# A scan-and-experts kernel: dt of blocks 8 to 15 spread by matmuls instead of loaded

### What does this kernel compute?

```python
# scan layer (x_conv has 128 channels, 16 states each; h0 = 0)
dt = softplus(x_conv @ W_dt + b_dt)
A_bar = exp(dt[..., None] * A);  B_bar = dt[..., None] * B[:, None, :]
h = A_bar * h + B_bar * x[..., None]
y = (h * C[:, None, :]).sum(-1)
t = t + (y * silu(x_gate)) @ W_out + b_out
# experts
w, idx = top2(softmax(t @ Wr + br)); xn = (t - mean) * rsqrt(var + 1e-5)
y_e = gelu((xn * g_e + b_e) @ W1_e + b1_e) @ W2_e + b2_e
t = t + sum over the best two of w_e / sum(w) * y_e
```

### What was edited?

Dt of blocks 8 to 15 is spread by matmuls, not loaded. For this dt (64 rows) is split in two float32r parts, stacked in `D2`: a rounded copy by ACT and the remainder by GpSimd; each selection matrix adds both parts up, in one float32r matmul for a block. The high part of the experts' input is computed a second time from PSUM in place of the cast, and the biased router logits stay in PSUM. In the head, mixing matmuls and the first group's projections are interleaved in another way, and the gate's Silu and C of group 0 come later. In the experts, the first matmuls of the second pair stand ahead of the transposes of the router weights, in place of the filling matmuls, and the broadcasts of the weights come one pair later.

```diff
-BY_PE = (12, 13, 14, 15)
-EXP_ORDER = (0, 1, 2, 3, 4, 5, 6, 7, 8, 9, 10, 12, 13, 11, 14, 15)
+BY_PE = (8, 9, 10, 11, 12, 13, 14, 15)
...
-        selD = sb("selD", [128, len(BY_PE), 128])
+        selD = sb("selD", [128, len(BY_PE), 128], f32r)
+        D2 = sb("D2", [128, T], f32r)
...
+        def pool_dlo(eng, g):
+
+            eng.wait_ge(S["dhi"], g + 1)
+            gp.tensor_tensor(D2[0:64, :], dts[64:128, g % 2, :], D2[64:128, :], ALU.subtract).then_inc(S["dlo"], 1)
...
-                gp.tensor_copy(selD[:, k, :].rearrange("p (s e) -> p s e", e=BLK),
-                               rep(ident[:, BLK * m:BLK * m + BLK], 1, ST)).then_inc(S["k_seld"], 1)
+                gp.tensor_tensor(selD[:, k, :].rearrange("p (s e) -> p s e", e=BLK), rep(ident[:, BLK * k:BLK * k + BLK], 1, ST),
+                                 rep(ident[:, BLK * m:BLK * m + BLK], 1, ST), ALU.add).then_inc(S["k_seld"], 1)
...
                 pool_slot(eng, i, p, 5)
                 weighted(2)
+                if nxt is not None:
+                    eng.wait_ge(S["cm"], SLOTS * i + 6)
+                    if prev is not None:
+                        eng.wait_ge(S["acc"], EXP * prev + 4)
+                    pool_dlo(eng, nxt)
+                    eng.wait_ge(S["dlo"], nxt + 1)
                 pool_slot(eng, i, p, 6)
...
+        def act_dhi(eng, g):
+
+            eng.wait_ge(S["dt"], g + 1)
+            since(eng, "dt_pe", len(BY_PE) * g)
+            a_.activation(D2[64:128, :], dts[64:128, g % 2, :], ACT.Copy).then_inc(S["dhi"], 1)
...
                 if nxt is not None:
                     act_c(eng, nxt, q)
-                act_decay(eng, i, 12)
+                act_decay(eng, i, 11)
                 if nxt2 is not None:
                     act_lnA1(eng, nxt2)
-                act_decay(eng, i, 13, 11)
+                act_decay(eng, i, 12, 13)
...
                     for n in range(EXP):
                         act_gelu(eng, prev, n)
-                        if n == 0:
+                        if n == 0 and nxt is not None:
+                            act_dhi(eng, nxt)
+                        if n == 1:
                             act_wt(eng, prev)
-                        if n in range(1, 5):
-                            act_wb(eng, prev, n - 1)
+                        if n in range(2, 6):
+                            act_wb(eng, prev, n - 2)
...
             act_siluz(eng, 0)
-            act_silug(eng, 0)
...
-            act_c(eng, 0, 0)
...
             act_decay(eng, 0, 0, 1)
+            act_c(eng, 0, 0, XA)
             act_lnA2(eng, 1)
             act_decay(eng, 0, 2, 3)
+            act_dhi(eng, 0)
             a_.preload_act_table_set("silu_and_others")
             act_siluz(eng, 1)
+            act_silug(eng, 0)
             act_silug(eng, 1)
...
             since(eng, "f1", EXP * KC * g)
-            v.tensor_copy(X2[0:64, :], xnt2[:, :]).then_inc(S["xh2"], 1)
+            for h in range(2):
+                q = slice(64 * h, 64 * h + 64)
+                v.tensor_tensor(X2[0:64, HW * h:HW * h + HW], P[q, XB, 0:HW], rqs[q, :], ALU.mult).then_inc(S["xh2"], 1)
...
+            biased = P[:, XC, 64:64 + 4 * EXP].rearrange("p (c e) -> p c e", e=EXP)
...
-            v.tensor_tensor(rt[:, 1], rt[:, 0], rep(rv[:, 0], 2, EXP), ALU.subtract).then_inc(S["dd"], 1)
+            v.tensor_tensor(rt[:, 1], biased, rep(rv[:, 0], 2, EXP), ALU.subtract).then_inc(S["dd"], 1)
...
-            eng.wait_ge(S["dt"], g + 1)
-            if m == 12:
+            eng.wait_ge(S["dlo"], g + 1)
+            if m == 8:
                 since(eng, "yg", g)
-            elif m == 13:
+            elif m == 9:
                 eng.wait_ge(S["sp_relu"], so_far(g, 2))
             else:
-                eng.wait_ge(S["aexp"], NBLK * g + EXP_ORDER.index(m - 2) + 1)
-            pe.matmul(P[:, (YS, XA)[m % 2], :], selD[:, m - BY_PE[0], :], dts[:, g % 2, :],
+                eng.wait_ge(S["aexp"], NBLK * g + m - 1)
+            pe.matmul(P[:, (YS, XA)[m % 2], :], selD[:, m - BY_PE[0], :], D2[:, :],
                       start=True, stop=True).then_inc(S["dt_pe"], 1)
...
-            mixed(1)
-            outputs(3)
             eng.wait_ge(S["k_misc"], 14)
             eng.wait_ge(S["res_ready"], 1)
             pe_cenA(eng, 0, XA)
+            pe_varA(eng, 0, XA)
+            mixed(1)
+            pe_projz(eng, 0)
+            outputs(3)
+            pe_dtz(eng, 0)
+            pe_projg(eng, 0)
             mixed(2)
             mixed(3)
...
                     pe_pair(eng, prev, 0)
+                    pe_f1(eng, prev, 2)
+                    pe_f1(eng, prev, 3)
                     pe_wt(eng, prev)
-                    pe_warm(eng, 3)
-                    for n in range(1, 5):
+                    pe_f2(eng, prev, 0)
+                    pe_f2(eng, prev, 1)
+                    for n in range(2, 6):
                         pe_pair(eng, prev, n)
-                        pe_wb(eng, prev, n - 1)
-                    for n in range(5, 8):
+                        pe_wb(eng, prev, n - 2)
+                    for n in range(6, 8):
                         pe_pair(eng, prev, n)
```

More of the change, by code:

```diff
@@ L58 @@
 cen1 sq1 var1 ln1 rs1 xn1 z_mm g_mm xc sg
-dtz_mm b_mm c_rep_mm sp_abs sp_exp sp_ln sp_relu cs dt u dt_out u_out dt_in0 dt_in1 dt_in2 dt_pe u_in0 u_in1 u_in2 u_in3 col0 aexp
+dtz_mm b_mm c_rep_mm sp_abs sp_exp sp_ln sp_relu cs dt u dt_out u_out dt_in0 dt_in1 dhi dlo dt_pe u_in0 u_in1 u_in2 u_in3 col0 aexp
 bm scan cm ysum
@@ L245, in sp_spread @@
         def sp_spread(sp_, g, p):
-            since(sp_, "dt_in2", 16 * (g - 1))
+            since(sp_, "dt_in1", 16 * (g - 1))
             since(sp_, "u_in3", 16 * (g - 1))
@@ L324, in step_input @@
             since(eng, "dt_out", 16 * (g - 1))
-            since(eng, "dt_pe", len(BY_PE) * (g - 1))
+            since(eng, "dlo", g - 1)
             by.tensor_tensor(dts[:, p, :], rl[:, :], sp[:, :], ALU.add).then_inc(S["dt"], 1)
@@ L353, in pool_acc @@
             gp.tensor_tensor(acc[:, p, :], prev, mes[:, e % 4, :], ALU.add).then_inc(S["acc"], 1)
+        def pool_dlo(eng, g):
+            eng.wait_ge(S["dhi"], g + 1)
+            gp.tensor_tensor(D2[0:64, :], dts[64:128, g % 2, :], D2[64:128, :], ALU.subtract).then_inc(S["dlo"], 1)
         def pool_x2(eng, g):
-            eng.wait_ge(S["xh2"], g + 1)
+            eng.wait_ge(S["xn2"], 2 * (g + 1))
+            eng.wait_ge(S["xh2"], 2 * (g + 1))
             eng.wait_ge(S["cm"], min(SLOTS * (g + 1) + 2, SLOTS * G))
@@ L445, in _ @@
             eng.wait_ge(S["res_ready"], 4)
+            pool_restart(eng, 0, 2)
             pool_restart(eng, 0, 3)
             pool_restart(eng, 0, 0)
+            eng.wait_ge(S["col0"], 3)
+            pool_dlo(eng, 0)
             def body(i, p, nxt, nxt2, prev):
@@ L456, in weighted @@
                             pool_acc(eng, prev, q, e)
+                if i == 0:
+                    eng.wait_ge(S["dlo"], 1)
                 pool_slot(eng, i, p, 0)
@@ L462, in body @@
                     step_input(eng, gp, nxt, q)
-                if i > 0:
-                    pool_restart(eng, i, 2)
                 pool_slot(eng, i, p, 1)
@@ L469, in body @@
                 pool_slot(eng, i, p, 2)
-                if i == 0:
-                    pool_restart(eng, 0, 2)
                 pool_slot(eng, i, p, 3)
@@ L530, in act_softplus, with act_c @@
             a_.activation(sp[:, :], sp[:, :], ACT.Ln, bias=onet[:, 0:1]).then_inc(S["sp_ln"], 1)
-        def act_c(eng, g, p):
+        def act_c(eng, g, p, bank=XC):
             eng.wait_ge(S["c_rep_mm"], g + 1)
             since(eng, "cm", SLOTS * (g - 1))
-            a_.activation(Cs[:, p, :], P[:, XC, :], ACT.Identity, bias=bbcol[:, 1:2]).then_inc(S["cs"], 1)
+            a_.activation(Cs[:, p, :], P[:, bank, :], ACT.Identity, bias=bbcol[:, 1:2]).then_inc(S["cs"], 1)
+        def act_dhi(eng, g):
+            eng.wait_ge(S["dt"], g + 1)
+            since(eng, "dt_pe", len(BY_PE) * g)
+            a_.activation(D2[64:128, :], dts[64:128, g % 2, :], ACT.Copy).then_inc(S["dhi"], 1)
         def act_decay(eng, g, *blocks):
@@ L609, in _ @@
             a_.activation(Aexp[:, :], P[:, 7, 192:192 + NBLK], ACT.Exp).then_inc(S["a_exp"], 1)
-            eng.wait_ge(S["ffn_g"], 1)
-            a_.activation(W1H[:, :, :], W1g[:, :, :], ACT.Copy).then_inc(S["ffn_h"], 1)
             eng.wait_ge(S["r_add"], 3)
@@ L616, in _ @@
                 a_.activation(part, part, ACT.Relu, scale=1.0 / 3.0).then_inc(S["r_ready"], 1)
+            eng.wait_ge(S["ffn_g"], 1)
+            a_.activation(W1H[:, :, :], W1g[:, :, :], ACT.Copy).then_inc(S["ffn_h"], 1)
             def body(i, p, nxt, nxt2, prev):
@@ L640, in body @@
                 act_decay(eng, i, 14, 15)
+                if prev is None:
+                    act_dhi(eng, nxt)
                 if prev is not None:
@@ L673, in _ @@
             act_lnA1(eng, 1)
-            eng.wait_ge(S["res_ready"], 4)
             act_decay(eng, 0, 0, 1)
```

(87 more changed lines are left out.)

### What does the profiler show before the change?

One profiled execution on the slowest core, in us unless ns is written; L12 is line 12 of the kernel. 1 busy time (PEld: TensorE's weight loads), 2 busy tenths in 40 slices (PEclk: granted clock), 3 DMA queues, 4 the chain that ended last, 5 costly groups with the idle time before them and its releaser, 6 DMA issues.

```text
span 433.4 us, 5426 instructions
## 1 busy us (share of the span) xinstructions
PE 349.9 (81%) x1676; PEld 187.7 (43%) x1676; DVE 344.2 (79%) x452; ACT 277.4 (64%) x450; POOL 258.1 (60%) x267
## 2 busy tenths in 40 slices
PE   0896879626589988989898899889978966996695
PEld 0672436312345435534553454345434523543452
DVE  3788346897189999999999999999989999992411
ACT  1002666915567897799679877977887767651372
POOL 8434004666337874886599478857875784583222
PEclk9996989959589999999999999999999999998899
DMA  8570069899989976998799969788986991000000
GB/s 210 169 148 2 0 166 223 222 227 225 230 199 209 222 185 138 218 224 200 170 222 206 216 157 228 188 197 189 223 194 145 232 226 30 2 0 14 0 0 12
DMA packets 22387, 67.90 MB, mean 157 GB/s; under 512 B 5052, under 2 KB 13400, under 8 KB 15448
## 3 DMA queue, kind: packets, MB, share of 16 engines
q1 hardware_dynamic: 21192, 66.73, 67.1%
q10 hardware_dynamic: 1168, 0.84, 0.8%
HBM read 62.32 MB, written 5.24 MB: 156 GB/s over the span
## 4 chain that ended last, share of the span: by engine, by line
PE 41%; DVE 20%; ACT 15%; issue 9%; DMA 6%; POOL 6%; SPq 0%; POOLq 0%; ACTq 0%; DVEq 0%
PE P L1126 10%; ACT av L553 8%; PE P L1112 6%; DMA av<-dt_scratch 5%; PE P L1113 5%; DVE hs L720 4%; DVE P L713 4%; POOL hs L341 3%; PE P L1100 2%; PE P L1160 2%; PE P L1142 2%; DVE X L761 2%; PE P L1016 2%; PE P L1023 2%; ACT L653 1%
## 5 line engine op out<-in xcount | busy, mean ns | idle before, releaser
L341 POOL TENSOR_TENSOR hs<-hs,Cs 128x1024 f32<-128x1024 f32 x64 | 151.7, 2371 | 75.3 <-DVE hs L720 75.3
L720 DVE TENSOR_TENSOR_SCAN hs<-av,P 128x1024 f32<-128x1024 f32 x64 | 146.3, 2286 | 4.8 <-POOL av L334 1.3
L591 ACT ACTIVATE hb<-P,b1c 128x512 f32<-128x512 f32 x128 | 81.3, 684 | 26.7 <-PE P L1113 24.7
L713 DVE SCALAR_TENSOR_TENSOR P<-P,bbcol,ub 128x1024 f32<-128x1024 f32 x62 | 79.7, 1286 | 1.5 <-PE P L1033 0.2
L1126 PE MATMUL P<-hb,W2s 128*64 128x256 f32 x512 | 68.8, 392 | 0.0
L553 ACT ACTIVATE av<-av,Aneg 128x510 f32<-128x510 f32 x92 | 59.6, 710 | 12.5 <-DMA av<-dt_scratch 11.5
L1112 PE MATMUL P<-X,W1H 128*128 128x512 f32 x128 | 57.2, 447 | 4.3 <-ACT av L553 3.0
L1113 PE MATMUL P<-X,W1L 128*128 128x512 f32 x128 | 51.3, 400 | 0.0
L353 POOL TENSOR_TENSOR accs<-accs,mes 128x256 f32<-128x256 f32 x56 | 41.0, 732 | 12.6 <-DVE mes L805 8.0
L1126 PEld LDWEIGHTS P<-hb,W2s 128*64 128x64 f32 x512 | 31.4, 136 | 32.4 <-issue 21.4
L805 DVE SCALAR_TENSOR_TENSOR mes<-P,cols,wbs 128x256 f32<-128x256 f32 x64 | 27.3, 468 | 19.5 <-PE P L1126 19.3
(11 more groups left out here) (186 smaller groups left out, 484.3 us busy)
## 6 DMA issues: line engine op xcount, KB each, us to landing
ub<-u_scratch SPq DMA_DIRECT2D x31, 1024.0 KB, 11.2
av<-dt_scratch SPq DMA_DIRECT2D x23, 1024.0 KB, 7.4
dt_scratch<-dts SPq DMA_DIRECT2D x7, 256.0 KB, 2.8
u_scratch<-rl SPq DMA_DIRECT2D x7, 256.0 KB, 2.8
av<-in_L_conv_Wr SPq DMA_DIRECT2D x2, 576.0 KB, 6.2
av<-in_L_conv_Wl SPq DMA_DIRECT2D x2, 576.0 KB, 7.1
res<-in_x SPq DMA_DIRECT2D x4, 256.0 KB, 4.5
hb<-in_L_ffn_W SPq DMA_DIRECT2D x2, 512.0 KB, 5.7
```

Of the source, the lines that this page charges most:

```text
L341: gp.tensor_tensor(hs[:, at, :, :], hs[:, at, :, :], rep(Cs[:, p, :], 1, 2), ALU.mult).then_inc(S["cm"], 1)
L591: a_.activation(hb[:, r % 4, :], P[:, (XA, XB)[r % 2], :], ACT.Gelu, bias=b1c[:, r:r + 1]).then_inc(S["gl"], 1)
L713: v.scalar_tensor_tensor(out=ring, in0=rep(P[:, BB, :], 1, 2), scalar=bbcol[:, 0:1], in1=ub[:, 2 * n:2 * n + 2, :], op0=ALU.add, op1=ALU.m ...
L720: v.tensor_tensor_scan(hs[:, (SLOTS * g + n) % RING].rearrange("p a t -> p (a t)"), av[:, 2 * n:2 * n + 2, :].rearrange("p a t -> p (a t)" ...
```

### How fast was the old version?

| | |
|---|---|
| median of 3 runs | 435.7 us (431.38 to 436.97) |
| profiled execution, time | 435.38 us |
| its span | 433.4 us |
| PE busy | 349.9 us (81%) |
| DVE busy | 344.2 us (79%) |
| ACT busy | 277.4 us (64%) |
| GpSimd (POOL) busy | 258.1 us (60%) |
| mean DMA rate | 157 GB/s |
| share of the chain that ended last | PE 41%, DVE 20%, ACT 15%, issue 9%, DMA 6%, POOL 6% |

### Did it help?

Change in run time: -4.1%.

The changed kernel took 416.98 us, the median of four runs (416.61 to 418.46); the kernel before, with a further run beside it, 436.34 us (431.38 to 437.28). The ratio is 0.9585, 95% interval 0.9508 to 0.9662: 19.4 us less by the medians. The two profiled executions are 16.7 us apart (spans of 433.4 and 416.7 us); what follows accounts for these 16.7 us.

A forecast was written before the change was run, and what follows sets the result against it. DVE was taken to bound mid-run, ACT close behind, and a dt load around 108 to 115 us. Gains of 6 (load), 2.5 (head), 4 (later groups) and 1 us (tail) sum to 13.5 us: 422 us, range 412 to 434 us.

The forecast's parts named there:

- The wait for the load: Around 108 to 115 us: DVE's 7.31 us idle behind ACT's wait for dt nearly all goes; 6 us counted.
- The head: Before the first scan: gate's Silu (0.69 us) and C eviction (0.67 us) leave the chain, mixing matmuls move; 2.5 us counted.
- The stretched DVE operations: Each later group: cast and router's subtraction, fed from PSUM, cost 1.4 us less; half counted, 4 us over six groups.
- The tail: At the kernel's end: a gain of 1 us.
- ACT as the bound: Extra copy and blocks 8 to 15 held until the gate: seven groups each grow 1.5 us, ending at 438 us.

### Why was the prediction right in direction, and which terms were off?

The main single cause of the measured outcome, worth close to half of it, is that ACT no longer stands still for a load of dt in group 1. Of blocks 8 to 15, whose dt is now spread by float32r matmuls, only 8 to 11 had been loaded; 12 to 15 were spread by fp32 matmuls already. In the kernel before, ACT waited 7.18 us for that load and DVE idled 7.31 us behind it; from the second scan of group 1 to the third it took 19.02 us. With the change it took 9.47 us, with the dt part of the change alone 9.92 us, and with everything but the dt part 19.32 us. With the same megabyte still moved in every group but nobody waiting for it, it took 9.47 us: the cause was the wait, not the traffic.

In kernel time the dt part alone took the kernel from 434.75 to 428.2 us, 6.5 us; put on top of all the rest it took it from 425.6 to 417.0 us, 8.6 of about 19 us. The other half is shared by the rest of the change, which alone took the kernel from 434.75 to 425.6 us, 9.2 us. Of that rest, the head and the operations fed from PSUM were each put back by themselves, which made the changed kernel 421.4 and 421.2 us long; the new order of the experts' matmuls was not.

The prediction was 422 us with 412 to 434 us, and faster by over 2% with a chance of 0.70; 417.0 us came, the direction right and the ratio 0.9585. Its sum of 13.5 us stands against 16.7 us between the profiled spans. That the sum is near is in part luck, as its terms were off in both directions:

- The wait for the load. The prediction said that nearly all of the 7.31 us that DVE idled in front of the experts' layer norm would go, and counted 6 us, the rest being kept for the wait of the new matmuls on the gate. It was right in mechanism and too small: the stretch up to the third scan of group 1 gained 9.5 us, and the rest of the group 1.15 us. The step that failed was to count only DVE's idle time ahead of the layer norm. In ACT's order the eviction of C and `rs` (the factor of the layer norm ahead of a later group's projections) also stood behind the load, and the router's logits stood behind matmuls that waited for ACT; for logits and `rs` DVE idled another 1.88 and 1.71 us in the kernel before. With the change the three waits shrank from 10.90 to 0.91 us, and ACT's wait for the new matmul behind the gate was 0.91 us. The kernel before with only the norm moved ahead of the load shows it too: the 7.3 us went, but DVE then idled 4.56 us for the logits and 3.06 us for `rs`, and the distance fell by only 3.4 us. In the same kernel the later groups became longer, and it took 440.2 us against 434.75 us.
- The head (counted 2.5 us, for the work moved out of the way of the first scan). The first scan came 5.3 us sooner, but group 0 was 4.1 us longer, so that 1.2 us were left at the start of group 1. The prediction left out that give-back, and only a part of it belongs to the head. The dt part alone lengthened group 0 by 2.2 us, where DVE's wait for `rs` in slot 4 grew from 1.87 to 3.6 us. Putting the old head back into the changed kernel shortened group 0 by 1.9 us, as the gate's Silu of group 0 then no longer stood between its slots and DVE waited 0.90 us and not 2.58 us for ACT's first step of softplus. Without the dt part 5.5 us of the lead were left at the start of group 1.
- The stretched DVE operations (the cast of the experts' input and the router's subtraction; counted 0.7 us in each of six groups, half of 1.4 us). The 1.4 us were right: 1.515 and 0.916 us became 0.87 and 0.19 us. The half was somewhat high: 0.46 us in groups 3 to 5, and 2.6 us over the five groups 2 to 6. The reason given for the half did not hold: ACT, said to have two more decays in that stretch, has as many decays ahead of `rs` as before, and its way there took 10.9 us, against 11.3 us before. What took the rest of the 1.4 us is that ACT had `rs` ready just when the stretched operations ended, so DVE now idles 0.90 us for it; the prediction named the router's Exp, which comes just behind and is waited for only in groups 6 and 7, 0.30 us. Two limits lie within half a microsecond. The PSUM-fed operations without the dt part took 0.06 us from the period (40.43 to 40.37 us, DVE idle 1.30 us for `rs`); the dt part without them took nothing (40.43 us); both together took 0.46 us. With the cast and the subtraction put back alone into the changed kernel the period was 40.43 us again and the kernel took 421.2 us.
- The tail (counted 1 us): 1.9 us from the last scan to the end. The order of the experts' matmuls was not run by itself. Over all the kernels here this stretch lies between 43.1 and 46.3 us, so that its share in this stays open.
- ACT as the bound, by which the time could have ended at 438 us, did not come: in a window of 200 us of later groups ACT was busy 164.7 us before and 163.3 us after, although it has the copy of 0.63 us more in each group. ACT waits for a spreading matmul three times in the whole kernel: 0.37 us in group 0, 0.91 us in group 1, and 4.17 us in group 7, where DVE does not wait behind it. Such a matmul is one instruction of about 0.5 us in float32r, where fp32 takes two of 0.6 us. That the order on ACT can become the bound is shown by the kernel with the norm ahead of the decays, whose groups took up to 43.6 us.

Of the stretched operations, the Trainium skill, in "SBUF — State Buffer", section "SBUF: two separate sides", states that DVE and GpSimd share one pair of SBUF ports as an exclusive lock, taken by a DVE operation in a two-port mode or with two SBUF inputs (the latter only against a GpSimd operation that reads SBUF), and that the loser waits for the whole instruction of the other. The traces agree: the cast took 0.42 us with GpSimd at rest and 1.55 us when it started within a multiplication of GpSimd, which it outlasted by 0.29 us; a subtraction with one input in PSUM took 0.19 us instead of 0.92 us.

### What carries over to other kernels?

When a late load ends an engine's wait, list everything that this engine does behind it up to the next point where others catch up, not only the first operation that they wait for: the idle time in front of that one is less than the load costs. Here moving that one operation ahead made the kernel 1% slower, and taking the dependence on the load away brought the stretch from 19.0 us to the 9.9 us of the later groups. Where two engines reach the same point within half a microsecond, relief of one alone can show next to nothing (0.00 and 0.06 us a group here), and of both together only as much as the slower one gains (0.46 us); count such a gain once, and only up to the second limit. A gain in the head has to be followed to the first steady group before it is booked: here 5.3 us had become 1.2 us, partly by the dt part's own cost in group 0. And a cause found by looking at one wait is to be weighed against the rest of the change: here the wait was the largest part and still not more than about half.

### What did the runs show of the hardware that was not expected?

A copy of the spread megabyte from DRAM to DRAM took 7.3 us to landing, about as much as the load of such a megabyte into SBUF in the same run (7.1 us; both are medians), and with 8.4 MB more in all the span was only 0.6 us longer, with the mean rate up from 143 to 163 GB/s. The scan of DVE, with one input in SBUF and one in PSUM, took 2.285 to 2.287 us in all its 64 instances of the kernel before, beside whatever GpSimd was doing.
